# A two-layer decoder on one core: the bias and the negated row maximum added to the attention scores in PSUM by identity products

## The chip, the cores and the metric

The kernel runs on one core of a Trainium2 chip. The metric is the device time of one execution in microseconds; lower is better.

## The reference

The input is `x`, 32 sequences of 128 tokens and 128 channels, with a context of 77 tokens for each sequence. Six sublayers follow each other, each with a residual and a layer norm. The first two are the ones that the change touches:

```python
# 1: self-attention, 16 heads of 8 channels
q, k, v = split(x @ W_attn + b_attn)
att = einsum('bqhd,bkhd->bhqk', q, k) / sqrt(8) / temperature
att = att + where(k_pos <= q_pos, slopes[h] * (k_pos - q_pos), -inf)
x = layernorm(x + softmax(att) @ v @ W_proj + b_proj)
# 2: cross-attention to the context, 16 heads of 8, no bias
x = layernorm(x + softmax(q @ k.T * 8 ** -0.5) @ v @ Wo + bo)
```

The other four are a mixture of 8 expert feed-forwards of which each token takes two (3), linear attention (4), cross-attention that samples five interpolated context places per head and token (5), and a feed-forward with a squared ReLU and five steps of a spiking neuron (6).

## The kernel before

The 32 sequences are worked in 8 groups of 4. A group has a first half, marked x (sublayers 1 to 3), and a second half, marked y (4 to 6). `schedule()` writes out one list of steps, `ORDER`, by hand; in it the y steps of one group stand between the x steps of the next. Every engine runs its own part of each step of that list in order (`run`): once for the first group's x half alone, seven times in a loop with the x half of a group and the y half of the one before, and once for the last y half alone. So the attention of the first group runs alone, and that of the seven others beside a y half. Engines meet only at semaphores: each PSUM bank has a counter "written" and one "emptied" (`product_done`, `product_read`, `bank_free`), and other signals count ready tiles.

Attention is worked in chunks of 4 heads of one sequence, 16 chunks a group. Step i of `("a1", i)` (self-attention) or `("a2", i)` (cross-attention) does this, in the function `attention` of each engine:

- GpSimd masks the keys of chunk i+2 to the channels of each head (`mask_keys`, L843), so that one product gives the scores of 4 heads, 128 queries by 4 x 128 (4 x 77) keys, in bank 0 or 1 by turns.
- TensorE multiplies the scores of chunk i (L485, recorded at L448, as all that go by the helper `mm`), transposes the probabilities of chunk i-4 (L492) into bank 2, and multiplies those of chunk i-5 with the values (L505, L448) into bank 3. After a sequence's four chunks the output product follows (`("y", s, b)`, L479).
- VectorE takes chunk i-1. In a1 it adds the bias from PSUM into the buffer `Pq` (L975) and takes the row maxima `mx` from there (L978). In a2 it takes the maxima from PSUM (L981) and subtracts them into `Pq` (L982).
- GpSimd subtracts the maxima of chunk i-1 in a1 (L870).
- ScalarE takes the exponential of chunk i-2, in place in `Pq` (L701), and copies the transposed chunk i-4 out of PSUM (L690).

The numerators and denominators of a sequence are copied out (L717), divided on VectorE (`divided_in`, L989 and L990), multiplied with the output weights, and added to the residual. The values carry columns of ones, from which the denominators come.

Of the y steps, these stand between the attention steps: in a1 the linear attention (up to `y4`, `norm4`), the queries and offsets of the sampling, and four blocks of its arithmetic on VectorE (`("place", 0)` to `("place", 3)`, L1120 to L1170); in a2 the heads 2 to 15 of the sampling attention. A head is, on TensorE, 5 products `uT,pick` with 512 columns and 60 small ones `tab,hit`, with the rectification on ScalarE (L780) and the weighting on VectorE (L1183). `score` and `mix` (L1192 to L1208) are blocks on VectorE for four heads at a time. `CHAIN` is the count of the links that VectorE waits for within a half; it is only a count.

## Time and profile before

| | |
|---|---|
| time of three runs, us | 2114.15, 2110.02, 2116.19 (median 2114.15) |
| span of the profiled execution, us | 2111.3 |
| TensorE busy | 1788.0 us, 85% |
| VectorE busy | 1474.8 us, 70% |
| ScalarE busy | 1008.4 us, 48% |
| GpSimd busy | 574.8 us, 27% |
| mean granted TensorE clock, share of full | 0.915 |
| a full pass of the loop | about 250 us |

The span is from the first to the last instruction of one profiled execution. The page of the profile gives no other time for that execution; its span lies among the three runs, 2.85 us under their median. Engine names in rows: PE is TensorE, PEld its weight loads, DVE VectorE, ACT ScalarE, POOL GpSimd. An fp32 product is recorded as two matmul instructions, a transpose as one. A matmul's recorded duration includes its way through the array and overlaps the next one's, so what an instruction costs in a stream is read from start to start. Names of tiles stand without their numbers: `tab,hit` for `hit` and `tab`, `early` for the pack that holds the identity.

### The profile page before, as it was taken

The numbers are of one execution on the slowest core, as the hardware profiler recorded it, in microseconds if no ns is written. First come the engines' busy times: TensorE is split into PE (matmuls) and PEld (weight loads), VectorE is DVE, ScalarE is ACT, GpSimd is POOL, SyncE is SP. The second block draws the span as 40 slices with busy tenths as digits, with TensorE's granted clock in tenths as the row PEclk, the third lists the DMA queues.
The fourth block names the chain that finished last, engine by engine and source line by source line (L and its number), as shares of the span: only waits on it lengthen the run. The fifth ranks groups of instructions, "written<-read, shape, count | busy, mean of one in ns | idle before, by whom it ended". The sixth has DMA issues, their size and how long they took to land. (4 is left out here: it accounts for less than half of the span.)

```text
span 2111.3 us, 46167 instructions
## 1 busy us (share of the span) xinstructions
PE 1788.0 (85%) x16160; PEld 1325.9 (63%) x16160; DVE 1474.8 (70%) x3791; ACT 1008.4 (48%) x1911; POOL 574.8 (27%) x817
## 2 busy tenths in 40 slices
PE   7889789987989879898898978898798987988593
PEld 4656667665766667666575666766576756766352
DVE  4545857678677777669676696767777786766565
ACT  4433466435663456524564346634475345642261
POOL 7203432033410633006220243204341062300020
PEclk9889989999999989999899999999899998999655
DMA  6000000000000000000000000000000000000000
GB/s 200 1 1 1 1 2 2 1 15 1 2 2 1 15 1 2 2 15 1 2 2 1 15 1 2 2 1 15 1 3 2 6 11 2 2 2 6 1 2 5
DMA packets 14696, 18.43 MB, mean 9 GB/s; under 512 B 1001, under 2 KB 11657, under 8 KB 14057
## 3 DMA queue, kind: packets, MB, share of 16 engines
q1 hardware_dynamic: 14440, 15.14, 2.4%
q8 instruction: 147, 2.41, 0.5%
q14 instruction: 109, 0.88, 0.1%
HBM read 13.04 MB, written 2.10 MB: 7 GB/s over the span
## 5 line engine op out<-in xcount | busy, mean ns | idle before, releaser
L780 ACT ACTIVATE hit<-ps,keys 96x512 bf16<-96x512 f32 x536 | 344.6, 680 | 117.5 <-PE ps L448 107.1
L843 POOL TENSOR_TENSOR KM<-kT,early 128x512 f32<-128x512 f32 (+1 forms) x256 | 222.9, 881 | 602.3 <-ACT kT L728 579.7
L448 PEld LDWEIGHTS ps<-tab,hit 96*128 96x128 bf16 x7680 | 298.3, 101 | 93.8 <-issue 35.6
L448 PE MATMUL ps<-uT,pick 96*96 96x512 f16 x640 | 289.7, 455 | 34.3 <-ACT hit L780 24.9
L890 POOL TENSOR_TENSOR scratch<-scratch 128x160 f32<-128x160 f32 x256 | 142.9, 559 | 637.8 <-DVE scratch L1183 637.8
L448 PE MATMUL ps<-pt,VM 96*128 96x128 f32 (+1 forms) x2048 | 289.2, 289 | 9.7 <-ACT pv L717 7.7
L448 PE MATMUL ps<-tab,hit 96*128 96x32 bf16 x7680 | 296.4, 180 | 0.0
L448 PEld LDWEIGHTS ps<-pt,VM 96*128 96x128 f32 (+1 forms) x2048 | 265.6, 203 | 16.6 <-ACT pv L717 12.6
L448 PE MATMUL ps<-xT,w_fc 128*128 128x512 f32 x512 | 241.4, 610 | 25.6 <-ACT hT L752 25.6
L752 ACT ACTIVATE hT<-ps 128x512 f32<-128x512 f32 x256 | 151.2, 597 | 233.2 <-PE ps L448 233.0
L448 PE MATMUL ps<-KM,qT 128*128 128x308 f32 (+1 forms) x512 | 232.2, 544 | 34.5 <-DVE Pq L982 10.9
L448 PEld LDWEIGHTS ps<-w_proj,hT 128*128 128x128 f32 x2048 | 235.9, 192 | 16.3 <-issue 16.3
L1183 DVE TENSOR_TENSOR scratch<-ps,w 128x320 f32<-128x320 f32 x256 | 124.5, 489 | 173.3 <-PE ps L448 173.1
L448 PE MATMUL ps<-w_proj,hT 128*128 128x128 f32 x2048 | 237.8, 275 | 0.0
L701 ACT ACTIVATE Pq<-Pq 128x512 f32<-128x512 f32 (+1 forms) x256 | 139.4, 545 | 180.7 <-POOL Pq L870 160.3
L492 PEld LDWEIGHTS ps<-early,Pq 128*77 128x77 f32 (+1 forms) x1024 | 125.4, 147 | 137.5 <-ACT pt L690 50.6
L492 PE MATMUL ps<-early,Pq 128*77 128x128 f32 (+1 forms) x1024 | 164.1, 284 | 52.9 <-ACT pt L690 39.9
L690 ACT COPY pt<-ps 128x512 f32<-128x512 f32 (+1 forms) x256 | 148.3, 579 | 113.0 <-PE ps L492 110.5
L448 PEld LDWEIGHTS ps<-xT,w_fc 128*128 128x128 f32 x512 | 86.7, 193 | 141.6 <-ACT hT L752 101.9
L870 POOL TENSOR_TENSOR Pq<-Pq,mx 128x512 f32<-128x512 f32 x128 | 138.9, 1085 | 133.4 <-DVE mx L978 133.2
L1083 DVE SCALAR_TENSOR_TENSOR xb<-ps,gw,xb 128x128 f32<-128x128 f32 x224 | 63.1, 344 | 91.1 <-PE ps L448 89.7
L448 PEld LDWEIGHTS ps<-KM,qT 128*128 128x128 f32 x512 | 81.8, 195 | 71.1 <-issue 24.7
(164 smaller groups left out, 2376.7 us busy)
## 6 DMA issues: line engine op xcount, KB each, us to landing
xin<-in_x_dram SPq DMA_DIRECT2D x8, 256.0 KB, 3.7
w_fc<-in_L_ffn_fc_w_dram SPq DMA_DIRECT2D x1, 2048.0 KB, 24.9
out_dram<-xs SPq DMA_DIRECT2D x16, 128.0 KB, 2.5
late<-in_late_dram SPq DMA_DIRECT2D x1, 1453.0 KB, 12.8
ctxin<-in_ctx_dram SPq DMA_DIRECT2D x8, 154.0 KB
hT<-in_mask_BxS_if_dram SPq DMA_DIRECT2D x1, 1232.0 KB, 13.2
bias<-in_c_bias_dram SPq DMA_DIRECT2D x1, 1024.0 KB, 9.7
pick<-in_c_pick_dram SPq DMA_DIRECT2D x1, 720.0 KB, 20.3
```

What stands on the lines that cost most here:

```text
L448: return pe.matmul(o, lhsT, rhs, start=start, stop=stop)
L492: m = pe.transpose(ap(("PT", s, k))[0:nk, n * P:(n + 1) * P], Pq[:, k % 4, n, 0:nk], ident[:, :])
L690: act.copy(dst, ap(name) if src is None else src).then_inc(em(name), 1)
L701: act.activation(Pq[:, k % 4, :, 0:nk], Pq[:, k % 4, :, 0:nk], ACT.Exp).then_inc(probs.sem, 1)
L752: act.activation(hT[:, e % 2, c, :], ap(name), ACT.Gelu).then_inc(em(name), 1)
L780: act.activation(hit[:, j % NHIT, :], ap(("hit", j))[0:NKP, :], ACT.Relu, bias=hitbias[:, :]).then_inc(em(("hit", j)), 1)
L843: pool.tensor_tensor(KM[:, i % 4, :, 0:nk], spread_rows(kT[:, b * nk:(b + 1) * nk], HC), headmask[:, c * HC:(c + 1) * HC].unsqueeze(2).bro ...
L870: pool.tensor_tensor(Pq[:, k % 4, :, :], Pq[:, k % 4, :, :], mx[:, k % 4, :].unsqueeze(2).broadcast_to([P, HC, P]), ALU.subtract)\
L890: pool.tensor_tensor(kvs[:, h % HH, 2 * p:2 * p + 2, :, :].rearrange("q b n e -> q (b n) e"), gwt[:, k % 4, :, :, 0, :].rearrange("q b n e ...
L1083: m = dve.scalar_tensor_tensor(out=ys[:, b, :], in0=ap(name)[:, b * P:(b + 1) * P], scalar=gw[:, b, e:e + 1], in1=(ys if e else xs)[:, b, ...
L1183: dve.tensor_tensor(gwt[:, k % 4, :, :, :, :].rearrange("q t n s e -> q t (n s) e"), src, bc(w, 2 * E), ALU.mult).then_inc(em(name), 1)
```

## The change

In self-attention TensorE first multiplies the bias by the identity into the scores' bank, and the score product is accumulated onto it. In both attentions VectorE then takes the row maxima, negated, straight from PSUM, and TensorE accumulates them, broadcast along the keys, by a second identity product. ScalarE's exponential reads PSUM and writes `Pq`, and its end is what empties the bank. VectorE's addition and subtraction and GpSimd's subtraction go. VectorE takes chunk i in step i (before i-1), and ScalarE chunk i-1 (before i-2). TensorE waits for the maxima of chunk i at the end of its own step i, ahead of the y steps that follow. The wait for the bias load moves from VectorE's queue to TensorE's, in front of the first projections of the first group; SyncE's loads stay in their order.

```diff
@@ signals
-        max_ready = signal("row_maxima_ready", NCHUNK)
-        shifted = signal("scores_shifted", NCHUNK)
-        probs = signal("probabilities_ready", 2 * NCHUNK)
+        max_ready = signal("row_maxima_ready", 2 * NCHUNK)
+        shifted = signal("scores_shifted", 2 * NCHUNK)
@@ TensorE, attention
-                    mm(ap(("S", s, i))[:, 0:HC * nk], qT[:, b * P:(b + 1) * P], KM[:, i % 4, :, 0:nk])\
+                    scores = ap(("S", s, i))[:, 0:HC * nk]
+                    if s == 1:
+                        c = i % NCH
+                        mm(scores, ident[:, :], bias1[:, c * HC:(c + 1) * HC, :], stop=False)
+                    mm(scores, qT[:, b * P:(b + 1) * P], KM[:, i % 4, :, 0:nk], start=(s == 2))\
                         .then_inc(wr(("S", s, i)), 1)
                 if 4 <= i < NCHUNK + 4:
                     k = i - 4
-                    pe.wait_ge(probs.sem, probs.at(g, (s - 1) * NCHUNK + k + 1))
+                    pe.wait_ge(em(("S", s, k)), product_read(g, ("S", s, k)))
...
+                if i < NCHUNK:
+                    pe.wait_ge(max_ready.sem, max_ready.at(g, (s - 1) * NCHUNK + i + 1))
+                    mm(ap(("S", s, i))[:, 0:HC * nk], ident[:, :],
+                       mx[:, i % 4, :].unsqueeze(2).broadcast_to([P, HC, nk]), start=False, shared=True)\
+                        .then_inc(shifted.sem, 1)
...
+                if step == "prep1" and g is START:
+                    pe.wait_ge(bias_loaded, 16)
@@ ScalarE, attention
-                if 2 <= i < NCHUNK + 2:
-                    k = i - 2
-                    if s == 1:
-                        act.wait_ge(shifted.sem, shifted.at(g, k + 1))
-                    else:
-                        act.wait_ge(em(("S", s, k)), product_read(g, ("S", s, k)))
-                    act.activation(Pq[:, k % 4, :, 0:nk], Pq[:, k % 4, :, 0:nk], ACT.Exp).then_inc(probs.sem, 1)
+                if 1 <= i < NCHUNK + 1:
+                    k = i - 1
+                    name = ("S", s, k)
+                    if k >= 4:
+                        act.wait_ge(wr(("PT", s, k - 4)), product_done(g, ("PT", s, k - 4)))
+                    act.wait_ge(shifted.sem, shifted.at(g, (s - 1) * NCHUNK + k + 1))
+                    src = ap(name)[:, 0:HC * nk].rearrange("p (h k) -> p h k", h=HC)
+                    act.activation(Pq[:, k % 4, :, 0:nk], src, ACT.Exp).then_inc(em(name), 1)
@@ GpSimd, first
-                    if s == 1 and 1 <= i < NCHUNK + 1:
-                        k = i - 1
-                        pool.wait_ge(max_ready.sem, max_ready.at(g, k + 1))
-                        pool.tensor_tensor(Pq[:, k % 4, :, :], Pq[:, k % 4, :, :],
-                                           mx[:, k % 4, :].unsqueeze(2).broadcast_to([P, HC, P]), ALU.subtract)\
-                            .then_inc(shifted.sem, 1)
@@ VectorE, attention
-                if 1 <= i < NCHUNK + 1:
-                    k = i - 1
...
-                    if s == 1:
-                        dve.tensor_tensor(Pq[:, k % 4, :, :], src, bias1[:, c * HC:(c + 1) * HC, :], ALU.add)\
-                           .then_inc(em(name), 1)
-                        dve.wait_ge(em(name), product_read(g, name))
-                        dve.tensor_reduce(mx[:, k % 4, :], Pq[:, k % 4, :, :], AX, ALU.max)\
-                           .then_inc(max_ready.sem, 1)
-                    else:
-                        link(g, dve.tensor_reduce(mx[:, k % 4, :], src, AX, ALU.max))
-                        dve.tensor_tensor(Pq[:, k % 4, :, 0:nk], src, bc(mx[:, k % 4, :], nk), ALU.subtract)\
-                           .then_inc(em(name), 1)
+                if i < NCHUNK:
+                    name = ("S", s, i)
+                    dve.wait_ge(wr(name), product_done(g, name))
+                    src = ap(name)[:, 0:HC * nk].rearrange("p (h k) -> p h k", h=HC)
+                    dve.tensor_reduce(mx[:, i % 4, :], src, AX, ALU.max, negate=True).then_inc(max_ready.sem, 1)
```

How the instructions stand on TensorE, in a self-attention step of a full pass, before (`KM,qT` the scores, `early,Pq` the transposes, `pt,VM` the values):

```order
L448 MATMUL ps<-KM,qT 128x512 [waits bank1_emptied]
L490 REGISTER_ALU [waits probabilities_ready]
L492 MATMUL ps<-early,Pq 128x128 [waits bank2_emptied]
L492 MATMUL ps<-early,Pq 128x128 x3
L448 MATMUL ps<-pt,VM 128x128 [waits bank2_emptied]
L448 MATMUL ps<-pt,VM 128x128 x3
```

and the same place with the change:

```order
L447 MATMUL ps<-bias,early 128x512 [waits bank1_emptied]
L447 MATMUL ps<-KM,qT 128x512
L493 REGISTER_ALU [waits bank1_emptied]
L495 MATMUL ps<-early,Pq 128x128 [waits bank2_emptied]
L495 MATMUL ps<-early,Pq 128x128 x3
L447 MATMUL ps<-pt,VM 128x128 [waits bank2_emptied]
L447 MATMUL ps<-pt,VM 128x128 x3
L447 MATMUL ps<-mx,early 128x512 [waits row_maxima_ready]
```

Two products of 512 columns have come to the step, and the last of them waits for VectorE before anything else of TensorE goes on.

On TensorE at the end of step 5 of the cross-attention in a full pass, where the head 7 of the y half follows, before:

```order
L448 MATMUL ps<-pt,VM 128x128 [waits bank2_emptied,bank3_emptied]
L448 MATMUL ps<-pt,VM 128x128 x3
L448 MATMUL ps<-uT,pick 96x512 [waits bank5_emptied]
L582 REGISTER_ALU [waits bank4_emptied]
L448 MATMUL ps<-tab,hit 128x32 [waits bank6_emptied]
```

and with the change:

```order
L447 MATMUL ps<-pt,VM 128x128 [waits bank2_emptied,bank3_emptied]
L447 MATMUL ps<-pt,VM 128x128 x3
L447 MATMUL ps<-mx,early 128x308 [waits row_maxima_ready]
L447 MATMUL ps<-uT,pick 96x512 [waits bank5_emptied]
L592 REGISTER_ALU [waits bank4_emptied]
L447 MATMUL ps<-tab,hit 128x32 [waits bank6_emptied]
```

The head now stands behind the wait for the maxima. On VectorE at the same place, after the last reduction of `("mix", 0)` (`o<-scratch`), before:

```order
L1208 TENSOR_REDUCE o<-scratch 128x32 x3
L970 REGISTER_ALU [waits sampled_output_ready]
L981 TENSOR_REDUCE mx<-ps 128x4 [waits bank2_written,bank0_written]
L928 REGISTER_ALU
L982 TENSOR_TENSOR Pq<-ps,mx 128x4x77 [waits vector_chain]
```

and with the change:

```order
L1198 TENSOR_REDUCE o<-scratch 128x32 x3
L973 REGISTER_ALU [waits sampled_output_ready]
L975 TENSOR_REDUCE mx<-ps 128x4 [waits bank1_written]
L1167 REGISTER_ALU
L1169 REGISTER_ALU [waits bank6_written]
L1173 TENSOR_TENSOR scratch<-ps,w 128x320 [waits sampled_keys_values_ready]
```

The maxima stay behind `("mix", 0)` in VectorE's queue, but they are now those of chunk 5 and not of chunk 4, and the subtraction is gone.

## Rows read from the trace of the kernel before

**Rows 1.** The page's totals: busy us (share of the span) and instructions.
```profile
PE 1788.0 (85%) x16160; PEld 1325.9 (63%) x16160; DVE 1474.8 (70%) x3791; ACT 1008.4 (48%) x1911; POOL 574.8 (27%) x817
```
**Rows 2.** Windows of a full pass: us, busy us of the engines, granted clock, DMA.
```profile
core 0: us, PE busy (x) PEld busy (x) DVE busy (x) ACT busy (x) POOL busy (x), PEclk, DMA share, GB/s
950.40:997.40 47.00, 42.18 (x241) 30.36 (x242) 42.42 (x83) 23.09 (x48) 34.07 (x38) 1.00 0.00 1
997.40:1030.60 33.20, 21.11 (x156) 15.26 (x154) 21.92 (x61) 15.06 (x31) 6.76 (x12) 0.80 0.00 1
1030.60:1090.60 60.00, 56.88 (x821) 45.20 (x822) 43.29 (x88) 40.11 (x78) 21.20 (x38) 0.97 0.01 2
...
1002.00:1008.00 6.00, 2.36 (x17) 2.17 (x17) 5.60 (x12) 1.80 (x3) 1.04 (x1) 0.92 0.00 0
1008.00:1014.00 6.00, 4.36 (x20) 3.77 (x19) 4.96 (x12) 0.85 (x2) 0.00 (x0) 0.51 0.01 3
```
**Rows 3.** Timeline of TensorE, a step of self-attention: start, duration, instruction, count.
```profile
972.43 1.02 PE L448 MATMUL ps<-KM,qT 128*128 128x512 f32 x2
973.30 0.60 PE L492 MATMUL ps<-early,Pq 128*128 128x128 f32 x4
973.73 1.06 PE L448 MATMUL ps<-pt,VM 128*128 128x128 f32 x8
974.63 1.02 PE L448 MATMUL ps<-KM,qT 128*128 128x512 f32 x2
```
**Rows 4.** Groups by line: count, busy us, mean ns, idle time before them.
```profile
L870 POOL TENSOR_TENSOR Pq<-Pq,mx 128x512 f32<-128x512 f32 x128 | 138.9, 1085 | 133.4 <-DVE mx L978 133.2
L978 DVE TENSOR_REDUCE mx<-Pq 128x4 f32<-128x512 f32 x128 | 87.8, 686 | 4.4
L975 DVE TENSOR_TENSOR Pq<-ps,bias 128x512 f32<-128x512 f32 x128 | 87.6, 684 | 48.8 <-PE ps L448 37.8 <-PE ps L492 8.5
L982 DVE TENSOR_TENSOR Pq<-ps,mx 128x308 f32<-128x308 f32 x128 | 61.4, 480 | 4.4
L448 PE MATMUL ps<-xT,early 128*128 128x512 f32 x32 | 21.3, 803 | 7.3 <-ACT xT L690 6.5 <-DVE xb L1083 0.8
```
**Rows 5.** Timeline of VectorE behind step 15 of the self-attention.
```profile
998.18 1.73 DVE L1120 TENSOR_TENSOR scratch<-scratch 128x320 f32<-128x320 f32 x2
999.95 0.49 DVE L1120 TENSOR_TENSOR scratch<-scratch,glen 128x320 f32<-128x320 f32 x1
...
1003.39 0.69 DVE L978 TENSOR_REDUCE mx<-Pq 128x4 f32<-128x512 f32 x1
...
1004.19 2.40 DVE L1120 TENSOR_TENSOR scratch<-scratch,glen 128x320 f32<-128x320 f32 x3
...
1009.76 0.29 DVE L990 TENSOR_TENSOR oT<-pv,rden 128x128 f32<-128x128 f32 x1
```
**Rows 6.** Timeline of TensorE in the cross-attention; in brackets the wait before.
```profile
1030.64 2.39 PE L448 MATMUL ps<-KM,qT 128*128 128x308 f32 x4 [0.87 <-ACT qT L741]
...
1052.38 0.38 PE L448 MATMUL ps<-uT,pick 96*96 96x512 f16 x1
...
1056.45 0.79 PE L448 MATMUL ps<-KM,qT 128*128 128x308 f32 x2 [1.03 <-DVE Pq L982]
...
1060.76 0.68 PE L448 MATMUL ps<-KM,qT 128*128 128x308 f32 x2
1061.28 0.60 PE L492 MATMUL ps<-early,Pq 128*77 128x128 f32 x4
```
**Rows 7.** Timeline of VectorE about step 5 of the cross-attention.
```profile
1048.06 0.82 DVE L1192 TENSOR_TENSOR scratch<-scratch,q 128x640 f32<-128x640 f32 x1
...
1055.41 0.48 DVE L981 TENSOR_REDUCE mx<-ps 128x4 f32<-128x308 f32 x1 [0.19 <-DVE o L1208]
```
**Rows 8.** TensorE in the first group's self-attention, and the load of the bias.
```profile
18.57 1.96 PE L448 MATMUL ps<-KM,qT 128*128 128x512 f32 x4 [0.82 <-ACT cT L690]
...
53.84 0.63 PE L492 MATMUL ps<-early,Pq 128*128 128x128 f32 x4
...
bias<-in_c_bias_dram SPq DMA_DIRECT2D x1, 1024.0 KB, 9.7
```

More of the change, by code:

```diff
@@ L38 @@
 START = (0, 0)
-CHAIN = (91, 113)
+CHAIN = (75, 113)
 PACKS = {
@@ L446, in _, with mm @@
         def _(pe):
-            def mm(o, lhsT, rhs, start=True, stop=True):
-                return pe.matmul(o, lhsT, rhs, start=start, stop=stop)
+            def mm(o, lhsT, rhs, start=True, stop=True, shared=False):
+                return pe.matmul(o, lhsT, rhs, start=start, stop=stop, skip_group_check=shared)
             def transpose_x(g, s, src):
@@ L965, in attention @@
                 nk = (P, NKEY)[s - 1]
-                if 1 <= i < NCHUNK + 1:
-                    k = i - 1
-                    c = k % NCH
-                    name = ("S", s, k)
+                if i < NCHUNK:
+                    name = ("S", s, i)
                     dve.wait_ge(wr(name), product_done(g, name))
-                    if k >= 4:
-                        dve.wait_ge(wr(("PT", s, k - 4)), product_done(g, ("PT", s, k - 4)))
                     src = ap(name)[:, 0:HC * nk].rearrange("p (h k) -> p h k", h=HC)
-                    if s == 1:
-                        dve.tensor_tensor(Pq[:, k % 4, :, :], src, bias1[:, c * HC:(c + 1) * HC, :], ALU.add)\
-                           .then_inc(em(name), 1)
-                        dve.wait_ge(em(name), product_read(g, name))
-                        dve.tensor_reduce(mx[:, k % 4, :], Pq[:, k % 4, :, :], AX, ALU.max)\
-                           .then_inc(max_ready.sem, 1)
-                    else:
-                        link(g, dve.tensor_reduce(mx[:, k % 4, :], src, AX, ALU.max))
-                        dve.tensor_tensor(Pq[:, k % 4, :, 0:nk], src, bc(mx[:, k % 4, :], nk), ALU.subtract)\
-                           .then_inc(em(name), 1)
+                    dve.tensor_reduce(mx[:, i % 4, :], src, AX, ALU.max, negate=True).then_inc(max_ready.sem, 1)
                 b = divided_in(i)
@@ L1060, in first @@
                 half_now[0] = "x"
-                if step == "prep1" and g is START:
-                    dve.wait_ge(bias_loaded, 16)
                 if step == "prep2" and g is START:
```

## The prediction

> **What bounds the kernel now.** I read the totals first [rows 1]. TensorE is busy 85% of the span, VectorE 70%; no engine is full, and the share says nothing about a stage. So I cut one of the seven alike passes of the loop into stages [rows 2]. In steps 0 to 15 of the self-attention of that pass (950.4 to 997.4) TensorE shows 42.2 of 47.0 us busy and VectorE 42.4: both are nearly full, and TensorE has at most 4.8 us to spare. In the stretch behind it (997.4 to 1030.6) TensorE has 12 us free while VectorE works off a backlog of sampling arithmetic. In the cross-attention (1030.6 to 1090.6) TensorE is busy 56.9 of 60.0 us. TensorE's own row of instructions then gives the price of a step, read from start to start, since recorded durations overlap [rows 3]: the 512-column score product takes 973.30 - 972.43 = 0.87, the four transposes 0.43, the four products with the values 0.90 us. They follow each other without a gap: 2.2 us a step. A cross-attention step costs 0.52 for the score product (1061.28 - 1060.76) [rows 6], so 1.85 in all.
>
> So in these two stages TensorE is the engine that a change must not load. The engines that the change relieves are VectorE and GpSimd, which wait there as often as they are waited for.
>
> **What is taken away.** The groups by line price it [rows 4]: 128 VectorE additions of the bias (0.68 us), 128 VectorE subtractions (0.48) and 128 GpSimd subtractions (1.09), 288 us of work on two engines. VectorE saves 0.72 a step in self-attention by start-to-start times. What of it is on the path is only the place where VectorE ends a stage. That is behind step 15: the last row maximum there is worked out at 1003.39, between two blocks of sampling arithmetic, and the output division of sequence 2 ends at 1010.05 [rows 5]. TensorE waits for that division. GpSimd's subtraction goes too, and with it two stretched VectorE rows: two operations took 1.73 us and three took 2.40 while GpSimd subtracted, against 0.49 for each alone [rows 5], about 1.6 us more than they need.
>
> **What is added.** Per self-attention step two 512-column products (bias, negated maximum), per cross-attention step one of 308 columns. No such product by the identity exists in the trace, but the score product has the same columns, type and size of stationary operand. Bounds: the shortest is nothing, if it found only idle time; the longest is twice 0.803 us, the mean of the two instructions of the 512-column query and key products [rows 4], 1.6 us. I take the nearest row, the score product's interval: 0.86 and 0.52 [rows 3, 6]. A clean step becomes 3.9 us (was 2.2) and 2.4 us (was 1.85). In all 256 x 0.86 + 128 x 0.52 = 287 us of TensorE time.
>
> The Trainium skill, "TensorE: Matmul & The Clock Gate", section "Back-to-back issue gap", gives about 216 ns from one isolated product of 512 columns to the next. Each of our products is recorded as two instructions, so by that rule an added one would be 0.43 us and the whole addition 143 us. The rows contradict it for this type: 0.43 us is what each of the two instructions takes.
>
> **The new wait.** TensorE now ends each step by waiting for the row maximum of the same step, and everything of TensorE stands behind it: the other group's work, then the next scores. Before, scores had to be taken only two steps later. VectorE needs the product's end, 0.2 us, then 0.69 us for the maximum [rows 4], 0.48 in cross-attention [rows 7]. The cover is the transposes and value products, 1.33 us, so from step 5 on nothing is lost if VectorE is free. Steps 0 to 3 have no cover: 4 x 0.94 us. Step 4 has only the transposes, and VectorE comes from 3.5 us of the other group's arithmetic: 1.3 us. Later blocks on VectorE between maxima (up to 4 us) fit into the 3.9 us or more that TensorE now spends from one maximum to the next.
>
> **Self-attention of a full pass.** Steps 0 to 15: 47.0 us, plus 32 x 0.86 = 27.5, plus 5 of new waits, minus what was idle before and is now covered, about 7: 4.8 us by the record [rows 2], and some 2 more by start times, since the recorded end of a product before a wait lies behind the time at which the next could have started. That is 72.6, ending 25.6 later. The maximum of step 15 is known 1.1 us before that end. From there VectorE needs 8.6 us to the end of the division that ended at 1010.05 (11.9 from 998.18, minus 1.3 of addition and maximum, 0.2 of a residual, 1.6 of stretching, and rounding). It ends near 1030.5: **+20.4 us**.
>
> **Cross-attention of a full pass**, walked against the timeline. Steps 0 and 1 run at the low clock: their two score products together take 2.39 us [rows 6], against 1.04 for two at full clock, so an added one is 1.0 there and a maximum is ready 0.9 us late: +3.2 at step 2. Steps 2 and 3 +1.03 each, step 4 +0.7. At step 5 VectorE is in 7 us of score and mixing arithmetic, begun at 1048.06, and takes the maximum only at 1055.41 [rows 7]. TensorE had ended its step at 1052.38 and filled the time with a whole head of the other group; it then lost 1.03, until 1056.45 [rows 6]. Now it must wait 3.5 us first, and the head comes after: +3.25. Step 6 costs nothing (0.5 replaces waits of the same size), steps 7 to 15 cost 0.5 each, with 0.65 and 1.1 us of wait at steps 13 and 15 behind two more such blocks, minus 1.3 of waits that fall away. Together **+14.1 us**.
>
> **The sum.** Seven full passes: 7 x (20.4 + 14.1) = 241.5. The first group's attention runs alone. Its steps 0 to 15 took 18.57 to 53.84, 35.3 us [rows 8]; now 4 x 3.5 + 3.5 + 11 x 3.9 + 0.6 = 61, +26. Its cross-attention, with no head beside it, costs 16 x 0.52 less small waits that go, +8. The bias load, which TensorE must now wait for ahead of its first projection, is one of the first loads and took 9.7 us [rows 8]; it lands about when that projection starts: nothing. Sum: +275 us on the profiled execution's 2111.3. That span is 2.9 below the median of the three runs, 2114.2, and I add the 275 to the median: **2389 us, 13% slower**.
>
> **Rivals.**
> 1. *VectorE is the bound, and its relief wins (faster).* For it: VectorE is busy 42.4 of 47.0, and 11.5 us plus the stretching would go from each of eight groups, 100 us: 2014. Against it: both stretches of self-attention together leave TensorE 16.9 us idle [rows 2] and it gets 27.5 more. It decides where a product costs 16.9/32 = 0.53 us or less; the rows say 0.86. Chance 0.02.
> 2. *Added products cost half* (0.43 and 0.26 us, the skill's figure above). Self-attention +6, cross-attention +10 a pass, 20 for the first group: 2246. Chance 0.02. That one of the two added products vanishes altogether is part of this.
> 3. *Waits are hidden better and the clock is given back.* The cross-attention waits vanish (14.1 becomes 8.3, 41 us in all), and the half-clock stretch of 1008 to 1014, granted 0.51 after TensorE was busy 2.4 us of 6 [rows 2], goes since TensorE is fuller there: 4.4 us busy at 1.2 instead of 2.4 GHz, 2 us by seven, 14. 2334. Chance 0.2.
> 4. *The new waits cost clock.* The stretch 1002 to 1008, in which TensorE was busy only 2.4 us of 6, was followed by the low clock [rows 2]; the 3.5 us wait at step 5, or the idle shares of steps 0 to 3, may do the same. A stretch like the one at 1008 costs 2 to 3 us, twice a pass: 2389 + 7 x 5 = 2424. The same page, "HAM oscillation — how this bites in real kernels", says idle gaps between bursts put the clock back; it would make this the rule and not the exception. The row at 1008 bears it out for one place. Chance 0.15.
> 5. *Next to nothing changes* because the products fill TensorE's idle time: excluded in steps 0 to 15 by the 4.8 us. Chance 0.01.
>
> **How the numbers follow.** The forecast has 0.6. The range takes rivals 3 and 4 in, with some microseconds for the size of waits: 2325 to 2435; outside are rivals 1, 2, 5 and errors of the walk. A measurement of this kernel tells about 0.3%, 6 us, from no change. Faster by over that 0.02, within it 0.01, slower 0.97.
>
> **What would show it.** Right: TensorE's 512-column products in self-attention three times as many, from bias to score product 0.86 us; in a clean self-attention step 3.9 us between score products; the wait before the product with the maximum large in steps 0 to 4 and in cross-attention step 5 (3 us), near zero elsewhere; the stage's end about 20 us later relative to its start; VectorE's busy time down by some 150 us, GpSimd's by 139, both idle waiting for TensorE. The exponential reads PSUM at 0.6 us as before. Wrong: added products at 0.43 us or less; waits at every step because the exponential or the maximum arrives late; a changed duration of the feed-forward steps, which I take as untouched.

## The result, and the profile after

The changed kernel takes **2454.68 us** (median of 4 runs, 2441.72 to 2466.40), where the kernel before took 2114.77 (median of 4, 2110.02 to 2116.19): a ratio of 1.1618, 95% interval 1.1571 to 1.1664, 16% slower. The prediction had the direction and missed the size: +275 us forecast, +340 measured, 20 us above the upper end of the range. The profiled execution took 2454.62 us, its span 2452.7, 341.4 longer than the span before.

The totals of the page after:

```profile
PE 2137.4 (87%) x16928; PEld 1486.6 (61%) x16928; DVE 1297.1 (53%) x3535; ACT 1011.5 (41%) x1911; POOL 439.6 (18%) x689
```

Against [rows 1], TensorE has 768 more instructions (384 added products of two each) and 349 us more busy time, VectorE 178 us less and GpSimd 135 less. TensorE's share rose only from 85% to 87%, though the span grew by a sixth: the share was never the measure. The groups by line:

```profile
L447 PE MATMUL ps<-mx,early 128*128 128x512 f32 x256 | 135.4, 611 | 28.5 <-DVE mx L975 28.5
L447 PE MATMUL ps<-bias,early 128*128 128x512 f32 x256 | 131.6, 596 | 5.7 <-ACT cT L700 5.7
L447 PE MATMUL ps<-mx,early 128*128 128x308 f32 x256 | 114.4, 534 | 52.8 <-DVE mx L975 52.0
L712 ACT ACTIVATE Pq<-ps 128x512 f32<-128x512 f32 (+1 forms) x256 | 130.8, 511 | 208.7 <-PE ps L447 208.2
```

The idle time in front of the product with the maximum is 28.5 us in self-attention and 52.8 in cross-attention, and the exponential no longer waits for GpSimd but for TensorE.

**Self-attention came out as worked out.** TensorE's timeline of a full pass, start, duration, instruction, wait in brackets:

```profile
1114.62 1.12 PE L447 MATMUL ps<-bias,early 128*128 128x512 f32 x2 [0.73 <-ACT cT L700]
1115.58 1.02 PE L447 MATMUL ps<-KM,qT 128*128 128x512 f32 x2
1117.38 1.13 PE L447 MATMUL ps<-mx,early 128*128 128x512 f32 x2 [0.78 <-DVE mx L975]
...
1134.92 1.13 PE L447 MATMUL ps<-mx,early 128*128 128x512 f32 x2 [0.35 <-DVE mx L975]
...
1155.93 1.02 PE L447 MATMUL ps<-bias,early 128*128 128x512 f32 x2
1156.79 1.02 PE L447 MATMUL ps<-KM,qT 128*128 128x512 f32 x2
1157.64 0.60 PE L495 MATMUL ps<-early,Pq 128*128 128x128 f32 x4
1158.08 1.06 PE L447 MATMUL ps<-pt,VM 128*128 128x128 f32 x8
1158.97 1.03 PE L447 MATMUL ps<-mx,early 128*128 128x512 f32 x2
1159.84 1.02 PE L447 MATMUL ps<-bias,early 128*128 128x512 f32 x2
```

Read from start to start: bias 0.86 us (1156.79 - 1155.93), product with the maximum 0.87, a clean step 3.91 (1159.84 - 1155.93) without a wait, where [rows 3] had 2.20. Step 0 waits 0.78 us behind the recorded end of the score product, which by starts is the 0.94 us of the prediction (1117.38 - 1115.58 - 0.86); step 4 waits only 0.35. Behind step 15 VectorE's row reads:

```profile
1185.02 0.69 DVE L975 TENSOR_REDUCE mx<-ps 128x4 f32<-128x512 f32 x1
...
1189.60 1.54 DVE L1110 TENSOR_TENSOR scratch<-scratch,glen 128x320 f32<-128x320 f32 x3
...
1194.31 0.29 DVE L982 TENSOR_TENSOR oT<-pv,rden 128x128 f32<-128x128 f32 x1
```

The three operations that took 2.40 us beside GpSimd's subtraction in [rows 5] take 1.54, and the division ends at 1194.60, 8.9 us after the maximum's end.

**Cross-attention did not.** The same 1333 TensorE instructions, in two passes of this one execution, and the self-attention ahead of the first (windows of a whole stage: us, busy us of the engines with counts, granted clock, DMA share, GB/s):

```profile
1110.50:1203.03 92.53, 82.84 (x390) 53.85 (x390) 42.63 (x101) 32.50 (x70) 21.69 (x27) 0.97 0.00 1
1203.03:1331.43 128.40, 114.37 (x1333) 82.97 (x1332) 64.39 (x167) 66.42 (x126) 32.26 (x57) 0.77 0.01 2
1502.41:1618.54 116.13, 101.08 (x1333) 77.28 (x1332) 64.16 (x167) 65.63 (x127) 32.26 (x57) 0.93 0.01 2
```

Two passes of the kernel before, same view:

```profile
1271.06:1370.59 99.53, 89.74 (x1302) 70.32 (x1300) 70.19 (x183) 65.95 (x126) 32.28 (x57) 0.95 0.01 2
1018.58:1121.46 102.88, 93.10 (x1302) 71.68 (x1300) 70.21 (x183) 66.19 (x127) 32.26 (x57) 0.90 0.01 2
```

VectorE's busy time is the same in the two passes after (64.4 and 64.2), TensorE's is 13.3 us apart: nothing but TensorE's clock differs. The granted clock has two levels here, 1.00 (2.4 GHz) and 0.50 (1.2 GHz), so a stage's time at 1.2 GHz is its length x (1 - granted) x 2: 59.1 us in the pass from 1203.03, 16.3 in the one from 1502.41, 10.0 and 20.6 in the two before (the clock is rounded to two digits, which leaves such a figure uncertain by about 1 us). Cutting every stage of both traces this way (a stage starts where ScalarE copies its transposed keys; the cross-attention ends where ScalarE takes the exponential of the gates of sublayer 3) gives, in us:

| stage | predicted change | before | after | measured change |
|---|---|---|---|---|
| self-attention, first group | +26 | 52.9 | 78.2 | +25.3 |
| self-attention, 7 passes | 7 x 20.4 = +142.8 | 507.8 | 647.5 | +139.7 |
| cross-attention, first group | +8 | 61.2 | 74.7 | +13.4 |
| cross-attention, 7 passes | 7 x 14.1 = +98.7 | 706.4 | 865.3 | +158.9 |
| of it at 1.2 GHz | as before | 105.8 | 295.6 | +189.8 |
| the rest | 0 | | | +4.1 |

60 of the 66 missing us are in the cross-attention of the seven passes. Its passes took 121.4, 128.4, 121.3, 128.4, 116.1, 121.3, 128.4, and their time at 1.2 GHz was 34.0, 59.1, 34.0, 59.1, 16.3, 34.0, 59.1. The three lengths lie on a line: 12.3 us for 42.8 us more at 1.2 GHz, 5.2 for 17.7, so 0.29 us each. At that rate the 189.8 us more at 1.2 GHz are 55 of the 60 us. Near the end of the stage every pass of either kernel has a stretch of 10 to 14 us at 1.2 GHz. The row of windows of 12 us at the head of the same two passes shows where:

```profile
core 0: us, PE busy (x) PEld busy (x) DVE busy (x) ACT busy (x) POOL busy (x), PEclk, DMA share, GB/s
1203.03:1215.03 12.00, 9.05 (x84) 4.87 (x83) 5.01 (x27) 8.27 (x14) 4.54 (x10) 0.74 0.01 3
1215.03:1227.03 12.00, 10.34 (x75) 5.45 (x75) 3.16 (x6) 3.48 (x6) 2.94 (x5) 0.50 0.00 0
1227.03:1239.03 12.00, 11.37 (x125) 6.75 (x125) 3.26 (x7) 5.09 (x8) 2.31 (x5) 0.50 0.01 1
1239.03:1251.03 12.00, 11.77 (x165) 8.88 (x163) 7.22 (x17) 7.75 (x14) 4.21 (x7) 0.84 0.01 3
1251.03:1263.03 12.00, 8.92 (x82) 6.62 (x83) 5.08 (x10) 3.63 (x6) 3.28 (x6) 0.59 0.00 0
...
1502.41:1514.41 12.00, 8.47 (x88) 4.94 (x87) 5.50 (x28) 8.10 (x14) 4.97 (x10) 1.00 0.01 3
1514.41:1526.41 12.00, 10.29 (x147) 6.71 (x146) 4.74 (x9) 6.18 (x11) 4.29 (x8) 1.00 0.01 1
1526.41:1538.41 12.00, 11.86 (x213) 9.17 (x212) 7.39 (x15) 9.23 (x17) 3.84 (x7) 1.00 0.01 3
1538.41:1550.41 12.00, 8.68 (x88) 6.63 (x88) 5.88 (x13) 4.02 (x7) 4.18 (x7) 0.72 0.00 0
```

Two places differ from the kernel before. **(a)** In the pass from 1203.03 the clock falls in the first window, ahead of step 0 at 1215.03, and stays at 1.2 GHz through steps 0 to 3, 34 us in all (the four granted clocks 0.74, 0.50, 0.50 and 0.84 give it), TensorE busy 10.34 and 11.37 of 12 us; the other enters at 2.4 GHz, has the same waits, and keeps it. **(b)** Both fall around step 5. TensorE's timeline of both passes at steps 0 and 5:

```profile
1215.03 1.36 PE L447 MATMUL ps<-KM,qT 128*128 128x308 f32 x2 [0.87 <-ACT qT L752]
1216.97 1.40 PE L447 MATMUL ps<-mx,early 128*128 128x308 f32 x2 [0.57 <-DVE mx L975]
...
1254.11 1.40 PE L447 MATMUL ps<-mx,early 128*128 128x308 f32 x2 [3.31 <-DVE mx L975]
...
1512.59 0.76 PE L447 MATMUL ps<-KM,qT 128*128 128x308 f32 x2 [0.87 <-ACT qT L752]
1513.91 0.79 PE L447 MATMUL ps<-mx,early 128*128 128x308 f32 x2 [0.57 <-DVE mx L975]
...
1542.39 0.79 PE L447 MATMUL ps<-mx,early 128*128 128x308 f32 x2 [3.32 <-DVE mx L975]
```

The same two instructions are recorded with 1.40 us at the one clock and 0.79 at the other, behind waits of equal length. The wait of step 5 is 3.3 us in both, as in the walk (3.5).

The Trainium skill, "TensorE: Matmul & The Clock Gate", section "A second HAM failure mode: psum-queue depth-cycling", tells of a kernel whose short idle times between groups of products made the clock swing between the two levels. The rows of place (a) agree only in part: with waits of 0.57 us the clock did not swing but stayed at 1.2 GHz in one pass and at 2.4 GHz in the other.

### The profile page after: what moved, and what is told of

Read it like the earlier page. It is cut to its first block and busy times, and to the rows that moved or that the text cites. A ratio compares the mean times of both kernels' runs of the same rounds, so it can differ in the third digit from the quotient of the medians.

```text
span 2452.7 us, 46934 instructions
## 1 busy us (share of the span) xinstructions
PE 2137.4 (87%) x16928; PEld 1486.6 (61%) x16928; DVE 1297.1 (53%) x3535; ACT 1011.5 (41%) x1911; POOL 439.6 (18%) x689
## 5 line engine op out<-in xcount | busy, mean ns | idle before, releaser
L975 DVE TENSOR_REDUCE mx<-ps 128x4 f32<-128x512 f32 (+1 forms) x256 | 149.4, 584 | 495.7 <-PE ps L447 491.2
L447 PEld LDWEIGHTS ps<-tab,hit 96*128 96x128 bf16 x7680 | 304.7, 103 | 116.7 <-issue 65.6
L447 PE MATMUL ps<-uT,pick 96*96 96x512 f16 x640 | 310.4, 487 | 28.3 <-ACT hit L791 19.8
L447 PE MATMUL ps<-mx,early 128*128 128x308 f32 (+1 forms) x512 | 249.9, 572 | 81.3 <-DVE mx L975 80.5
L895 POOL TENSOR_TENSOR scratch<-scratch 128x160 f32<-128x160 f32 x256 | 142.8, 559 | 917.5 <-DVE scratch L1173 917.5
L447 PE MATMUL ps<-tab,hit 96*128 96x32 bf16 x7680 | 303.0, 182 | 0.0
L447 PE MATMUL ps<-pt,VM 96*128 96x128 f32 (+1 forms) x2048 | 282.0, 284 | 10.5 <-ACT pv L728 9.0
L447 PEld LDWEIGHTS ps<-pt,VM 96*128 96x128 f32 (+1 forms) x2048 | 260.2, 200 | 14.2 <-ACT pv L728 12.3
L447 PE MATMUL ps<-KM,qT 128*128 128x308 f32 (+1 forms) x512 | 243.0, 559 | 6.8 <-ACT qT L752 6.8
L447 PEld LDWEIGHTS ps<-w_proj,hT 128*128 128x128 f32 x2048 | 235.9, 192 | 16.3 <-issue 16.2
L712 ACT ACTIVATE Pq<-ps 128x512 f32<-128x512 f32 (+1 forms) x256 | 130.8, 511 | 208.7 <-PE ps L447 208.2
L447 PEld LDWEIGHTS ps<-mx,early 128*128 128x128 f32 x512 | 84.3, 207 | 140.9 <-DVE mx L975 140.5
## 6 DMA issues: line engine op xcount, KB each, us to landing
hT<-in_mask_BxS_if_dram SPq DMA_DIRECT2D x1, 1232.0 KB, 13.3
pick<-in_c_pick_dram SPq DMA_DIRECT2D x1, 720.0 KB, 16.6
```

The costliest lines, as they stand in the source:

```text
L447: return pe.matmul(o, lhsT, rhs, start=start, stop=stop, skip_group_check=shared)
L712: act.activation(Pq[:, k % 4, :, 0:nk], src, ACT.Exp).then_inc(em(name), 1)
L895: pool.tensor_tensor(kvs[:, h % HH, 2 * p:2 * p + 2, :, :].rearrange("q b n e -> q (b n) e"), gwt[:, k % 4, :, :, 0, :].rearrange("q b n e ...
L975: dve.tensor_reduce(mx[:, i % 4, :], src, AX, ALU.max, negate=True).then_inc(max_ready.sem, 1)
```

## The experiments

Two theories at the start. **Clock:** the waits put on TensorE cost, beside their own length, the clock of the cross-attention. **Size:** the products or waits cost more than priced, and the clock merely moved. Each edit is shown against the changed kernel unless said otherwise. "Low" is time at 1.2 GHz in the cross-attention of the seven passes, worked out as above. All ratios are to the kernel before on the same chip.

### The two halves by themselves

`e1_self_only` keeps the change in self-attention, and cross-attention is as before (maximum and subtraction on VectorE); `e2_cross_only` is the reverse. `MODE` chooses the code of either stage (1 self-attention, 2 cross-attention); `shift` is the change's wait for the maximum with its product.

```diff
+MODE = {1: "new", 2: "old"}
...
-                if i < NCHUNK:
+                if i < NCHUNK and MODE[s] == "new":
+                    shift(g, s, i)
```

> The change in self-attention alone; cross-attention as before. Theory A (the 60 us that the prediction missed come from waits inside the cross-attention steps, which leave TensorE at 1.2 GHz): 2114 + 25 for the first group + 7 x 20 = about 2280 us, and a full pass's cross-attention stage stays at about 100 us with 10 to 20 us at the low clock. Theory B (the low clock in cross-attention is brought in by the changed end of the self-attention before it): the cross-attention stages show 34 to 59 us at the low clock and 105 to 112 us length, 2310 to 2350 us in all.

Measured: 2283.23 us, ratio 1.08 (1.0721 to 1.0879). The self-attention stages are 91.9 to 92.6 us in six passes and 89.8 in one, as with the whole change. The seven cross-attention stages, whose code is untouched, took 718 us with 134 low, against 706 and 106 before. That is 12 us in one profiled execution of each kernel, less than the runs of the kernel before differ among themselves (2102.44 to 2130.55 in eleven), and no proof by itself; how the stages begin is taken up below.

> The change in cross-attention alone; self-attention as before. Theory A: full-pass cross-attention stages of 116 to 128 us with 16 to 59 us at the low clock, as in the changed kernel, self-attention stages of 72 us: 2114 + 13 + 7 x 23 = about 2288 us. Theory B: the low clock stays at 10 to 27 us a stage, which is then 116 us: about 2240 us.

Measured: 2253.29, ratio 1.0693 (1.06 to 1.0786), between the two numbers expected. Its cross-attention passes are of several kinds in one execution: 127.3 and 127.2 us (53 low), three of 114.2 (13.7 low), 116.9 and 121.0. The halves add up to 167 + 137 = 304 us, not 340: the rest appears only when both are there. By stages 30 of these 36 us are in the cross-attention of the seven passes, 835 us in e2 and 865 with the whole change.

### The waits without the products, the products without the waits

`e5_wait_only` takes the kernel before and lets TensorE wait, in cross-attention, for the maximum of its own chunk, with no product behind it. VectorE's work in cross-attention is as before, one step earlier.

```diff
+                if i < NCHUNK and MODE[s] == "waitonly":
+                    pe.wait_ge(max_ready.sem, max_ready.at(g, (s - 1) * NCHUNK + i + 1))
```

> The kernel before with the new wait alone, in cross-attention: VectorE takes chunk i in step i and TensorE waits at the end of step i for its maxima, with no product added. Theory A (waits bring the low clock): stages of cross-attention of 106 us (99.5 plus about 6.5 of waits) where the clock holds, longer where it does not, with over 25 us at the low clock in most passes; about 2170 to 2200 us. Theory C (the added products do it): 10 to 20 us at the low clock in each stage, about 2160 us.

`e6_products_only` takes the kernel before and does the score product three times in self-attention and twice in cross-attention, each time from the start, so that TensorE has the change's amount of work and no new wait.

```diff
+                    for _ in range(DUP[s] - 1):
+                        mm(scores, qT[:, b * P:(b + 1) * P], KM[:, i % 4, :, 0:nk])
```

> The kernel before with the products alone: the score product is made three times over in self-attention and twice in cross-attention, each overwriting the same bank, so TensorE has the work of the change and none of its waits. Theory A: the work costs 17 us a pass in self-attention and 8.5 in cross-attention, plus 30 for the first group, about 2325 us, as the kernel with the late product in both; cross-attention stages keep 10 to 25 us at the low clock. Theory C: 34 us and more at the low clock, 2360 us or more.

Measured: waits alone 2225.20, ratio 1.0532 (1.0495 to 1.0569), **+112 us with not one product added**, 318 us low, above the 2170 to 2200 expected. At 0.29 us each the 212 us more at 1.2 GHz are some 60 of the 112; the rest, some 50, is near the 63 us that TensorE waits there for the maxima. Products alone 2296.62, ratio 1.0884 (1.0836 to 1.0932), +183, and 117 low, hardly more than before's 106; about 2325 was expected. Three rows of TensorE's timeline of the first say what the waits are:

```profile
554.46 0.66 PE L451 MATMUL ps<-uT,pick 96*96 96x512 f16 x1 [0.57 <-DVE mx L1023]
...
560.50 0.65 PE L451 MATMUL ps<-uT,pick 96*96 96x512 f16 x1 [0.65 <-DVE mx L1023]
...
578.45 0.54 PE L451 MATMUL ps<-uT,pick 96*96 96x512 f16 x1 [3.32 <-DVE mx L1023]
```

So the products kept the clock and the waits lost it. The theory of size falls for the products: 287 us of them by their price lengthened the kernel by 183, as part of them filled idle time.

### The products one step later

In the next five kernels a chunk's product with the maximum stands one step later, behind the next score product, so that TensorE has work while VectorE takes the maximum. Nothing is left out. In e3 and e4 `MODE` has "late" for the whole stage in place of the list `LATE`.

```diff
                         .then_inc(wr(("S", s, i)), 1)
+                if 1 <= i < NCHUNK + 1 and (s, i - 1) in LATE:
+                    shift(g, s, i - 1)
...
-                if i < NCHUNK:
+                if i < NCHUNK and (s, i) not in LATE:
+                    shift(g, s, i)
```

> The changed kernel, but in cross-attention TensorE multiplies the maximum of chunk i-1 in step i, behind the scores of chunk i, so that VectorE has a step more and TensorE waits for nothing new; the same products. Theory A: stages of cross-attention of 108 us (99.5 plus 16 x 0.52) with 10 to 20 us at the low clock, about 2114 + 33 + 7 x 29 = 2350 us. Theory C (the added products themselves, more than the waits, bring the low clock): stages stay above 116 us with 34 us and more at the low clock, 2400 us or more.

> As the kernel with the late product in cross-attention, and the same in self-attention. Theory A: the waits of steps 0 to 4 in self-attention go too (four of about 0.94 and one of 0.35 us, eight groups, some 33 us): about 2320 us. What is left over the kernel before is then the 287 us of products less what idle time takes. If the waits in self-attention were hidden anyway, it equals the kernel with the late product in cross-attention alone.

> The changed kernel with the late product only for chunks 0 to 4 of the cross-attention, whose waits have little cover. If these short waits are what keeps TensorE at 1.2 GHz after the stage's start, the long runs of 34 us at the low clock go, stages are 111 to 117 us and the time about 2385 us. If the long wait at step 5 starts the low clock, the stages keep 34 us and more and the time stays above 2420 us.

> The changed kernel with the late product only for chunks 5, 13 and 15 of the cross-attention, which wait behind VectorE's blocks of score and mixing arithmetic (3.3 us at step 5). It should save these waits, 5 us a pass, and no more if the short waits of steps 0 to 3 are the cause of the low clock: about 2455 - 35 = 2420 us with stages that still reach 34 us at the low clock before step 5. If the long wait is the cause, the stages fall to 112 us and the time to about 2370 us.

> The changed kernel, with the products of the negated maximum of the first six steps of cross-attention (0 to 5) moved one step later, behind the next score product; steps 6 to 15 and self-attention as changed. Theory of two places (the short waits of steps 0 to 3 keep the low clock, the 3.3 us wait of step 5 brings it a second time): this takes both away and should give nearly all of what moving all sixteen products gave: 2360 to 2375 us, with 13 to 32 us at half clock in each pass's cross-attention. Rival (the low clock follows from how full TensorE is over the whole stage, or from how it enters it, whatever the place of the waits): between the runs that moved the first five (2389) and those behind the blocks (2403), and some passes with 45 us or more at half clock.

| moved one step later | time, us | ratio (interval) | low, us | low in single passes |
|---|---|---|---|---|
| nothing (the change) | 2454.68 | 1.1618 (1.1571 to 1.1664) | 296 | 16.3, 34.0 x3, 59.1 x3 |
| cross-attention 5, 13, 15 (e8) | 2402.70 | 1.1385 (1.1339 to 1.143) | 178 | 10.8 x3, 27 x2, 45.3 x2 |
| cross-attention 0 to 4 (e7) | 2389.05 | 1.1295 (1.1254 to 1.1337) | 180 | 13.3 to 35.1 |
| cross-attention all 16 (e3) | 2362.54 | 1.1155 (1.107 to 1.1241) | 181 | 19.8 to 31.6 |
| cross-attention 0 to 5 (e12) | 2344.65 | 1.1099 (1.1045 to 1.1153) | 134 | 10.7, 24.5, 19.8 x5 |
| all 16 in both stages (e4) | 2321.40 | 1.0978 (1.0898 to 1.1058) | 118 | 13.0 x4, 17.4, 24.5 x2 |

Each against the kernel before of its own session, the change loses 340 us, e8 289, e7 276, e3 246, e12 235 and e4 205. So e7 takes away 64, e8 51 and e12, which joins step 5 to steps 0 to 4, 105. The traces show the two places apart: around step 5 the clock falls in all seven passes of e7 and in none of e8 and e12. e12 came out 15 us below what was expected of it. It is also below e3, which moves more, but the intervals of the two ratios overlap, so that for steps 6 to 15 no place is shown to be the better one. e8 lies between its two theories, as each held for one place. The head of a pass of e12, in the same windows:

```profile
1152.33:1164.33 12.00, 9.04 (x85) 4.89 (x83) 5.02 (x27) 8.28 (x14) 4.56 (x10) 0.74 0.01 3
1164.33:1176.33 12.00, 11.96 (x153) 8.37 (x154) 5.23 (x10) 6.07 (x11) 4.21 (x8) 0.83 0.01 1
1176.33:1188.33 12.00, 11.75 (x210) 9.10 (x207) 7.54 (x16) 9.14 (x17) 4.52 (x8) 1.00 0.01 3
1188.33:1200.33 12.00, 12.00 (x138) 10.04 (x138) 6.33 (x14) 7.16 (x16) 4.00 (x7) 1.00 0.01 1
```

This pass enters exactly as the change's pass from 1203.03 (9.05 busy, 0.74), but without the waits TensorE is busy 11.96 of the next 12 us and is back at 2.4 GHz within them; and at step 5 there is no second fall. In e8, where steps 0 to 3 keep their waits, the second fall is gone and the first still lasts 34 us in two passes. e4 is 41 us below e3: without its waits the self-attention stage takes 87 to 88 us instead of 92 to 93, 33 us in seven passes, and their cross-attention, whose code is the same in both, is 19 us shorter with 118 us low instead of 181; the first group is 5 us longer.

Place (a) is made of two things. **The fall** comes ahead of the first score product of the stage, which starts 10 to 13 us into it, and so before any wait of that stage. It is there in 6 of the seven passes of the change, and in 5 of e1, 7 of e3, 5 of e7, 4 of e8 and 6 of e12, which all have the change's waits in self-attention: 33 of 42. Where self-attention is free of them it is there in 2 passes of the kernel before, 3 of e2, 3 of e5, 3 of e6, 2 of e4 and 0, 1 and 3 of the runs e9, e10 and e11 of the next section: 17 of 56. It goes with the waits of the self-attention ahead. **How long it lasts** goes with the waits of steps 0 to 3. The kernel before has a pass that enters like the one from 1203.03:

```profile
1018.58:1030.58 12.00, 9.11 (x84) 4.88 (x82) 5.02 (x27) 8.27 (x14) 4.48 (x10) 0.73 0.00 0
1030.58:1042.58 12.00, 11.94 (x190) 8.58 (x190) 6.59 (x14) 7.75 (x13) 4.78 (x9) 0.84 0.02 4
```

It is at 1.2 GHz for 10 us there and not for 34, as is every pass without these waits whose clock falls 5 to 6 us into the stage (22 in nine kernels); with the change's waits all seven such passes (three of the change, two of e2, two of e8) stay there for 34 us, and the two of e5 for 31. Passes that fall at about 4 us stay low for 17 us in the change and in the kernel before alike. All this is from one profiled execution of each kernel.

### The same relief of VectorE, with nothing for TensorE

Adding a value per row of queries needs no product: ScalarE's activation takes one value per partition as its bias operand. In the kernel before, VectorE stores the maximum negated, and ScalarE does the exponential in four activations, one per head of the chunk. Self-attention alone in `e11`, cross-attention alone in `e10`, both in `e9`. In cross-attention the maximum is also taken one step earlier, and the exponential reads PSUM. Of `e11`, against the kernel before:

```diff
@@ ScalarE, self-attention
...
-                        act.wait_ge(shifted.sem, shifted.at(g, k + 1))
-                    act.activation(Pq[:, k % 4, :, 0:nk], Pq[:, k % 4, :, 0:nk], ACT.Exp).then_inc(probs.sem, 1)
+                        act.wait_ge(max_ready.sem, max_ready.at(g, k + 1))
+                        for n in range(HC):
+                            m = act.activation(Pq[:, k % 4, n, :], Pq[:, k % 4, n, :], ACT.Exp,
+                                               bias=mx[:, k % 4, n:n + 1])
+                        m.then_inc(probs.sem, 1)
...
@@ GpSimd, self-attention
...
-                        pool.tensor_tensor(Pq[:, k % 4, :, :], Pq[:, k % 4, :, :],
-                                           mx[:, k % 4, :].unsqueeze(2).broadcast_to([P, HC, P]), ALU.subtract)\
...
@@ VectorE, self-attention
...
-                        dve.tensor_reduce(mx[:, k % 4, :], Pq[:, k % 4, :, :], AX, ALU.max)\
+                        dve.tensor_reduce(mx[:, k % 4, :], Pq[:, k % 4, :, :], AX, ALU.max, negate=True)\
```

> The kernel before with the subtraction of the row maximum taken from VectorE (cross-attention) and GpSimd (self-attention) and given to ScalarE: the maximum is stored negated, and the exponential is done by four activations, one per head of the step, each with its column of the negated maximum as the bias operand. In cross-attention the maximum is taken one step earlier and the exponential reads PSUM, as in the change. TensorE's work and the place of its waits stay as before; nothing waits for a maximum on TensorE. Theory (TensorE is what binds, and what the change lost was work and waits put on TensorE): the time cannot fall by more than TensorE's idle time behind VectorE. The stretched VectorE rows behind step 15 (1.6 us a pass) go, and in cross-attention 16 x 0.48 us of VectorE work goes, of which the two waits that the walk priced at 1.3 us a pass are the part on the path: 7 x 2.9 = 20 us less, 2095 us; the time at half clock in cross-attention stays near before's 10 to 27 us a pass. Rival (ScalarE takes VectorE's place): four activations take about 4 x 0.26 = 1.04 us where one took 0.545, so ScalarE's copies of the transposed probabilities come up to 0.5 us later; where TensorE waits for them it loses that: up to 5 us a pass, 2130 to 2150 us.

> The same edit in cross-attention alone; self-attention as in the kernel before, with GpSimd's subtraction. Theory: about half of the gain of the run with both, 7 x 1.3 = 9 us less, 2105 us; the self-attention stage stays at 72 to 73 us a pass. If ScalarE takes VectorE's place, 2115 to 2130 us. If the low clock of the cross-attention stage hangs on the gaps of its first steps, which stay as before here, the time at half clock stays 10 to 27 us a pass.

> The edit of the two runs before (exponential by four activations with the negated maximum as bias) in self-attention alone: GpSimd's 128 subtractions of 1.09 us go, cross-attention as in the kernel before. Theory: all of the gain of the run with both (2077.9 against 2109.7) is the self-attention stage, 72.3 us a pass before and 68.3 there, because VectorE's rows that ran 2 to 3 times as long beside GpSimd's subtraction no longer do and the last output division comes earlier: 2110 - 8 x 4 = 2078 us, and the self-attention stages at 66 to 68.5 us. Rival: the gain needs the room in cross-attention too (the stages carry each other's entry), then 2090 to 2105 us.

Measured: both **2077.91 us, ratio 0.9851 (0.982 to 0.9882)**, faster than the kernel before by 1.5% and than the change by 15%. Self-attention alone 2085.51, 0.987 (0.9821 to 0.9919); cross-attention alone 2112.16, 1.0006 (0.9984 to 1.0028), no difference. Expected were 2095, 2078 and 2105: the two together gained more than expected, each alone less, and e11 against e9 lies within the intervals. The self-attention stages of e9 are 66.0 to 68.4 us, together 475.2 where they were 507.8 (4.7 a pass); e11 has nearly the same, and its cross-attention has 10 to 21 us low where e9 has 14 to 16. Of e9 by line, and below it the two groups of the kernel before that answer to its last two:

```profile
L701 ACT ACTIVATE Pq<-Pq,mx 128x128 f32<-128x128 f32 x512 | 162.9, 395 | 53.2 <-DVE mx L983 52.5
L710 ACT ACTIVATE Pq<-ps,mx 128x77 f32<-128x77 f32 x512 | 122.8, 325 | 20.3 <-DVE mx L986 20.0
L1124 DVE TENSOR_TENSOR scratch<-scratch 128x320 f32<-128x320 f32 x56 | 27.5, 491 | 1.7
L1124 DVE TENSOR_TENSOR scratch<-scratch,glen 128x320 f32<-128x320 f32 x48 | 23.6, 491 | 1.4
```

```profile
L1120 DVE TENSOR_TENSOR scratch<-scratch 128x320 f32<-128x320 f32 x56 | 32.5, 581 | 1.7
L1120 DVE TENSOR_TENSOR scratch<-scratch,glen 128x320 f32<-128x320 f32 x48 | 29.6, 618 | 1.4
```

VectorE's stretched operations are at 0.49 us again once GpSimd no longer subtracts; in e10, which keeps the subtraction, the two groups read 581 and 618 ns as before. This is 11 us in all, 1.6 a pass (the y half of the last group has no attention beside it), of the 4.7 that a pass gains. Where the other 3.1 come from was not tried apart; GpSimd's 1.09 us in the way from maximum to exponential is gone too. ScalarE's longer work did not bite; its share went from 48% to 55%. In cross-attention VectorE lost 7 us of work a pass (70.2 to 63.4) and the stage gained next to nothing (100.4 us in five passes; before 100.9 on the mean): there TensorE binds.

## Why the prediction missed

- *What bounds the kernel*: right. TensorE's work sets the time in both stages; e10 relieves VectorE by 7 us a pass where TensorE is full and changes nothing, and e6 turns added products into time.
- *The price of a product*: right. 0.86 us taken and 0.86 measured for 512 columns. Products at half price (rival 2) are excluded.
- *The new waits, self-attention*: 0.94 us taken for steps 0 to 3, and the same measured by starts; 1.3 for step 4, 0.35 measured. Clean steps 3.9 taken, 3.91 measured; the division 8.6 us behind the last maximum, 8.9 measured. The stage: +20.4 taken, +20.0 a pass measured; first group +26 and +25.3. Part of that agreement is luck: the seven stages also got 37 us at 1.2 GHz back (79.7 before, 42.6 after), which at 0.29 us each are 1.5 us a pass that the walk did not have.
- *The new waits, cross-attention*: at step 5 3.5 us taken, 3.3 measured. At steps 2 and 3 +1.03 us each was taken; in the pass that entered at full clock step 2 takes 4.86 us from score product to score product, where a full-clock pass before takes 3.50, +1.36. In that pass the stage cost 16.6 us against 14.1.
- **The step that failed** is the walk of the cross-attention, "Steps 0 and 1 run at the low clock", with everything from step 2 on priced at full clock. The pass walked, from 1018.58, is one of only two of the seven before that begin at the low clock, and it is back at 2.4 GHz by step 2. With the waits the clock did not come back at step 2: three of the seven passes stayed at 1.2 GHz for 34 us and three more for 17 (as one of the seven before did), and all seven fell about step 5, for 7 to 10 us. In the pass from 1203.03 step 2 begins 10.1 us behind step 0, where the pass walked has 5.5: +4.6, with +3.2 taken. Of the 60 us missed there, 17.5 are 7 x (16.6 - 14.1). The other 43 are clock: 52.6 us by which the passes after lie above the one of 116.1, less 9.9 by which those before lay above 99.5. Some of the 17.5 is clock too, as even the pass of 116.1 has 6 us more at 1.2 GHz than the ones of 99.5.
- *Rival 4* had the mechanism and both places, from the row at 1002 to 1008, with a chance of 0.15 and a price of 2 to 3 us twice a pass, +35 in all. Its price came from a single 6 us stretch; measured were up to 59 us at 1.2 GHz a pass where the kernel before had 10 to 27, at 0.29 us each. Rival 3 had more chance than rival 4. Of it only a part came: in the self-attention stages the time at 1.2 GHz fell from 10 to 13 us a pass to 4 to 7; the waits of cross-attention did not vanish.
- *The first group's cross-attention*: +8 taken, +13.4 measured, with 34.3 us low against 23.3.
- *The bias load costs nothing*: right. TensorE's first projection does stand behind the load, but for no longer than it stood behind ScalarE's copy before (the upper row is of the kernel after, the lower of the one before):

```profile
10.88 3.58 PE L447 MATMUL ps<-xT,early 128*128 128x512 f32 x4 [2.09 <-DMA bias<-in_c_bias_dram]
12.17 3.78 PE L448 MATMUL ps<-xT,early 128*128 128x512 f32 x4 [2.04 <-ACT xT L690]
```

Shown by the runs: that waits without products lower the clock (e5), that products without waits don't (e6), and that the two places are separate (e7, e8, e12). That the fall ahead of step 0 goes with the waits of the self-attention stage is read off fourteen traces of one execution each; one pair of them, e3 and e4, takes these waits alone away (7 passes and 2), and no run has them without their products. Not settled is also why one pass of the same execution enters steps 0 to 3 at full clock and another not. The passes' code is the same, and the length of what runs ahead differs by a microsecond or two; no run isolates what decides it.

## What to carry to other kernels

Before work is moved to TensorE, price the waits that come with it apart from the products: here in cross-attention alone waits with no product cost 112 us. A wait of half a microsecond can cost more than half a microsecond where the clock is already down; walk such a stage at both clock levels and let the range hold both. A subtraction of one value per row can go into the bias operand of the activation that follows instead of onto the engine that binds: here it gained 1.3% in self-attention and nothing in cross-attention, where TensorE stayed full.

## What the runs showed of the hardware

- With waits of 0.57 us at four steps, TensorE busy 10.34 and 11.37 of 12 us, the granted clock stayed at 1.2 GHz; without these waits, busy 11.94 and 11.96 of 12, it came back; and a pass at 2.4 GHz kept it with the waits and only 10.29 of 12. The same stretch of program can stand at either level.
- Runs of one kernel differ through this: the four runs of the change took 2441.72, 2454.62, 2454.74 and 2466.40 us with a mean granted clock of 0.898, 0.889, 0.889 and 0.883.
- Time at 1.2 GHz cost 0.29 us per us in the passes of the change. Work that never waits would lose 0.5 at half the clock; that the waits, of equal length at both levels, make the difference is an argument and was not tried.
- An activation of 128 columns with a column of values as bias is recorded with 395 ns, and one of 77 with 325, where one over the whole chunk (512 or 308) without it took 545 on average; eight of the 128-column ones in a row ended after 2.47 us, 0.31 each. The Trainium skill, "ScalarE: Activation LUTs", section "What ACT_TABLE_LOAD costs", gives (N + 335)/1.2 ns for an activation with such a bias, an estimate of 386 and 343 ns for these two, and the rows agree within 20 ns.
- GpSimd's subtraction stretched VectorE's two-operand additions and products of 320 elements from 0.49 us to 0.58 and 0.62 on average (up to 0.87 while it ran, [rows 5]); in the three traces of e9, e11 and the change, which do without it, they are at 0.49, and in e10, which keeps it, at 0.58 and 0.62.
